# Splitting eight chunks of FFN weights in the loop after attention

## The edit

All eight chunks are split in the loop after attention, one at the end of each turn. Chunk 7's low part stays after the routing. The two engines' loops become plain unrolled ones, so that each turn can name its chunk.

```diff
@@ -68,7 +68,6 @@
 PLACE = {item: i for i, item in enumerate(SEQ)}
 
 CHUNK = 1024
-SPLIT_AT = (9, 10, 11, 12, 14, 15)
 
 NS = (2 * B * N + E * (P - 1)) // P
 RING = 8
@@ -457,11 +456,7 @@
             for n in range(2, NP):
                 sp.wait_ge(s_ready, PLACE["scores", n - 2, NU - 1] + 1)
                 load(n, n % 2)
-                for j in range(2, 6):
-                    if n == SPLIT_AT[j - 2] + 2:
-                        sp.wait_ge(ff_split, j - 1)
-                        load_weights(j)
-            for j in (6, 7):
+            for j in range(2, 8):
                 sp.wait_ge(ff_split, j - 1)
                 load_weights(j)
             sp.wait_ge(an_done, 2 * BT)
@@ -681,21 +676,18 @@
                     square(i, NU * n + kk)
                 elif n:
                     values_hi(i, n)
-                if kind == "scores" and kk == 4 and n in SPLIT_AT:
-                    chunk_hi(SPLIT_AT.index(n))
                 if kind == "scores" and kk == OUT_AT[0]:
                     act.wait_ge(av_done, NU * n + HALF0_DONE + 1)
                     for s in range(2):
                         nc.scalar.activation(*y_copy(n, 0, s), ACT.Copy).then_inc(y_free[0], 1)
 
-            for j in (6, 7):
-                chunk_hi(j)
-            with act.Fori(0, BT) as t:
+            for t in range(BT):
                 for b in range(B):
                     act.wait_ge(at_ps, t * 2 + (b + 1) + 2)
 
                     act.wait_ge(o_ps, t * 2 + (b + 1))
                     nc.scalar.activation(aTh[b].rearrange("p a t -> p (a t)"), wide(b), ACT.Copy).then_inc(at_hi, 1)
+                chunk_hi(t)
             stddev(2)
             for c in range(CH):
                 act.wait_ge(xn_done, CH + c + 1)
@@ -885,8 +877,6 @@
                     low(g)
                     if kk == VALUES_LOW_AFTER and n + 1 < NP:
                         values_lo(PLACE["values", n + 1, None], n + 1)
-                    if kk == 8 and n in SPLIT_AT:
-                        chunk_lo(SPLIT_AT.index(n))
                     if n and kk == OUT_AT[1]:
                         evacuate(n - 1)
             evacuate(NP - 1)
@@ -946,10 +936,9 @@
                 residual(t, 1)
                 row_statistics(t, 1)
 
-            with v.Fori(0, BT // 2 - 1) as it:
-                for j in range(2):
-                    step_vector(it * 2 + j)
-            step_vector(BT - 2)
+            for t in range(BT - 1):
+                step_vector(t)
+                chunk_lo(t)
             attention_low(BT - 1, 1)
             for step_of in (gated, residual, row_statistics):
                 for b in range(B):
@@ -1035,8 +1024,7 @@
             link(nc.vector.tensor_tensor(used_f, used_f, tab[:, T_DUMP:T_DUMP + NS], ALU.mult))
             nc.vector.tensor_tensor(to_i, used_f, to_f, ALU.add).then_inc(idx_done, 1)
 
-            for j in (6, 7):
-                chunk_lo(j)
+            chunk_lo(7)
             v.wait_ge(exp_done, 1)
             link(nc.vector.tensor_tensor(rk, rk, cand, ALU.mult))
             link(nc.vector.tensor_reduce(out=mx[:], in_=rk, axis=AX.X, op=ALU.add))
```

## The program it belongs to

```python
q_f, k_f, k_enc_f = taylor_exp(q), taylor_exp(k), taylor_exp(k_enc)   # 1, x/2, x (x) x / (4 sqrt 2)
y1 = einsum('bhnm,bhme->bhne', tril(q_f @ k_f.T), v)
y2 = einsum('bhnm,bhme->bhne', q_f @ k_enc_f.T, v_enc)
out = (y1 + y2) / ((q_f * (k_enc_f.sum + cumsum(k_f))).sum(-1) + EPS)
x = x + ga * (out.reshape(B, N, H * HD) @ Wout.T)
h = layernorm(x) * (1 + cb) + sb
scores = h @ Wr + br                         # the best 2 of E = 8 experts
h1 = gelu(einsum('td,edp->etp', h, W1) + b1) # W1: 8 x 128 x 512
y  = einsum('etp,epd->etd', h1, W2) + b2     # W2: 8 x 512 x 128
x = x + gb * sum_of_the_two_chosen(weight * y)
```

## The kernel as it stood

| | |
|---|---|
| time, median of 3 | 542.04 us (541.9 to 542.44) |
| the profiled execution | 541.27 us, span 539.5 us |
| TensorE busy | 418.7 us, 78% of the span |
| VectorE busy | 408.6 us, 76% |
| ScalarE busy | 305.0 us, 57% |
| GpSimd busy | 240.2 us, 45% |

### Profiler output for the unedited kernel

The page is one execution under the profiler, slowest core; times in us unless marked ns, Lnnn a source line. Parts: engine busy times, 40 slices in busy tenths (PEclk is TensorE's granted clock), DMA queues, the critical chain, the costliest instruction groups (busy, mean ns, idle before and its releaser), DMA issues.

```text
span 539.5 us, 19878 instructions
## 1 busy us (share of the span) xinstructions
PE 418.7 (78%) x8165; PEld 329.4 (61%) x8165; DVE 408.6 (76%) x641; ACT 305.0 (57%) x455; POOL 240.2 (45%) x232
## 2 busy tenths in 40 slices
PE   2657799999999999999978968781323999888830
PEld 2323578777887777777766758671312776667630
DVE  5797789998899989999985958997884544434427
ACT  3545777887778888888757823340320544443422
POOL 2140345434544455345441457680006577777720
PEclk9988799999999999999997989995555999998975
DMA  8001411111111111222210110000201111111225
GB/s 275 15 5 42 141 35 33 40 37 36 37 42 43 37 36 39 69 75 76 79 44 2 43 40 1 0 2 1 78 1 34 37 51 52 50 47 55 47 93 165
DMA packets 22456, 27.42 MB, mean 51 GB/s; under 512 B 6787, under 2 KB 15363, under 8 KB 22245
## 3 DMA queue, kind: packets, MB, share of 16 engines
q1 hardware_dynamic: 19876, 21.09, 13.6%
q0 software_dynamic: 2496, 5.12, 3.2%
HBM read 13.14 MB, written 4.65 MB: 33 GB/s over the span
## 4 chain that ended last, share of the span: by engine, by line
PE 42%; DVE 23%; issue 11%; ACT 8%; POOL 7%; DMA 5%; SPq 2%; POOLq 0%; DVEq 0%; ACTq 0%
PE ps L1208 7%; PE ps L1193 6%; ACT arena L665 5%; PE ps L1209 5%; PE ps L1210 5%; DVE arena L866 4%; PE ps L1098 3%; POOL scratch_y L569 3%; PE ps L1242 3%; PE ps L1100 3%; PE ps L1099 3%; DMA C<-scratch_h,arena 2%; SPq L438 2%; POOL arena L514 2%; POOL C L556 2%
## 5 line engine op out<-in xcount | busy, mean ns | idle before, releaser
L514 POOL TENSOR_SCALAR_AFFINE_SELECT arena<-arena 128x256 f32<-128x256 f32 (+1 forms) x112 | 110.8, 1008 | 164.3 <-ACT arena L665 163.9
L866 DVE TENSOR_TENSOR arena<-arena 128x1024 f16<-128x1024 f32 x128 | 160.2, 1270 | 17.5 <-POOL arena L514 11.3
L665 ACT ACTIVATE arena<-ps,sqb 128x1024 f32<-128x1024 f32 x128 | 135.4, 1113 | 20.3 <-PE ps L1229 18.1
L1208 PEld LDWEIGHTS ps<-arena 128*128 128x128 bf16 x896 | 82.5, 97 | 30.1 <-issue 24.5
L1208 PE MATMUL ps<-arena 128*128 128x65 f16 x896 | 96.2, 195 | 1.6 <-DVE arena L866 1.0
L1209 PE MATMUL ps<-arena 128*128 128x64 f16 x896 | 95.4, 196 | 0.0
L1210 PE MATMUL ps<-arena 128*128 128x65 f16 x896 | 94.7, 193 | 0.0
L720 ACT ACTIVATE arena<-ps,b1s 128x128 f32<-128x128 f32 x156 | 44.5, 368 | 75.5 <-PE ps L1100 75.5
L1210 PEld LDWEIGHTS ps<-arena 128*128 128x128 f16 x896 | 84.1, 100 | 0.0
L1209 PEld LDWEIGHTS ps<-arena 128*128 128x128 bf16 x896 | 84.1, 98 | 0.0
L556 POOL DMA_INDIRECT C<-scratch_h,arena x39 | 41.4, 1061 | 53.8 <-DVE arena L1030 42.2
(11 more groups left out here) (236 smaller groups left out, 1302.7 us busy)
## 6 DMA issues: line engine op xcount, KB each, us to landing
arena<-w_dram SPq DMA_DIRECT2D x8, 512.0 KB, 3.7
arena<-w2h SPq DMA_DIRECT2D x64, 32.0 KB, 2.3
arena<-w2l SPq DMA_DIRECT2D x64, 32.0 KB, 2.0
C<-scratch_y SPq DMA_DIRECT2D x4, 384.0 KB, 6.5
xs<-x_dram SPq DMA_DIRECT2D x4, 256.0 KB, 3.6
arena<-wvT_dram SPq DMA_DIRECT2D x1, 1024.0 KB, 8.1
arena<-w1h SPq DMA_DIRECT2D x32, 32.0 KB, 2.0
arena<-w1l SPq DMA_DIRECT2D x32, 32.0 KB, 2.0
```

The source lines that it names most:

```text
L514: return nc.gpsimd.affine_select(out=ap, in_=ap, compare_op=ALU.is_ge, fill=0.0, base=0, pattern=[[0, ap.shape[1]], [1, P]], channel_multi ...
L665: nc.scalar.activation(A32[g % A_BUFS], Sb[i % S_BUFS], ACT.Square, bias=sqb[:, 0:1], scale=SQ_SCALE).then_inc(sq_done, 1)
L866: nc.vector.tensor_tensor(Alo[g % A_BUFS], a, hi, ALU.subtract).then_inc(lo_done, 1)
L1208: mm(y, hi[rows, off:off + P], vv[:, 0:HD + 1], start=first and m == 0, stop=True, skip_group_check=True)
```

## On the chip

Run time went down by 1.2%.

The changed kernel takes 534.62 us (533.83 to 537.39, 4 runs) beside 541.97 us of the kernel before (539.97 to 542.44, 4 runs): ratio 0.988, 95% interval 0.9836 to 0.9925. So it is faster, by 1.2%, which is clear of noise and small. The profiled execution took 535.27 us, with a span of 533.5 us.

The account below looks back on a forecast made before the run. The prediction took attention as bound by TensorE and VectorE together, and VectorE as close to full in the loop after it. Sum: 542.0 - 11.0 + 8.4 = 539.4 us; it predicted 539.3, between 534.5 and 544.5.

Parts of the forecast that it names:

- Attention: Attention without its six splits: five at 0.54 us and one at 8.34 leave the path, about 11 us less.
- The loop with the subtractions: Loop after attention: seven turns each get a VectorE subtraction of 1.22 us, counted as 7 at 1.2, 8.4 us more.
- ScalarE's copies and the loads: Loop after attention: ScalarE has gaps for its 1.05 us, and chunks loaded two turns ahead land in time; nothing added.
- The strongest way to the other side: Loop: each subtraction also waits out a 1.91 us normalisation, 22 us, 553 in all, 546 at half; slower had chance 0.20.
- Routing: Stretch behind the routing: one split leaves, freeing 1.2 us of VectorE where TensorE is not waiting for it, so 0.

## Review

### Why the prediction was right on the side and the range, and wrong in two of its terms

**The main cause, outright.** The change gains 11.0 us in attention, mostly by ending one wait for loads, and 7.15 us by unrolling the loop after attention, and gives back about 14 us there for the splits (the copy on ScalarE and the subtraction on VectorE that make a chunk's high and low part). With nothing but both loops unrolled, the kernel took 533.45 us beside 540.59; with nothing but the waiting split moved, 533.41 us. Each of these alone is worth as much as the whole change.

**The time itself, said to be 539.3 us: in the range by 0.12 us.** The kernel was said to gain 2.7 us and gained 7.35, to 534.62 us, where the range began at 534.5. That it fell inside is luck: two terms of the sum were wrong with opposite signs, and 2.46 us of the difference between the two traces lie where the programs do the same work.

**Attention, said to give 11.0 us: right in the sum.** From the evacuation of the ninth pair of heads to that of the last it went from 115.30 to 104.27 us, 11.03 less. The prediction read pairs with a split as 0.54 us longer than plain ones and one as 8.34 us longer; with four splits kept in attention, it took 0.53 more for each. With the waiting split alone moved behind the landing of its loads, attention was 6.55 us shorter, so that one wait is the larger part, somewhat less than the 8.34 - 0.54 = 7.8 us of the prediction. The six splits, placed so, cost 4.48 us more than none, where six at 0.54 are 3.2; the two misses cancel. ScalarE stood 5.2 us. TensorE did nothing from 282 to 284 us, its granted clock was 0.50 (1.2 GHz) from 286 to 290, and it was 1.00 again from 292; over the pair it averaged 0.86, and 1.00 with the split moved.

**Unrolling, not in the sum at all: wrong, by 7.15 us.** The prediction took the loops' new form as a means for naming the chunk. It had seen that a residual was held up behind GpSimd, but not that a small shift of its start could end that. Unrolling alone brought the loop from 54.68 to 47.53 us; with VectorE's unrolled alone it was 49.51. The reason is an order of two engines. The residual is a VectorE sum of two tensors in SBUF, 0.29 us when free. In the kernel before, where its address is in a register, it started 0.43 us after its addend (the product that it adds), at 336.09 us, when GpSimd's normalisation had started at 335.87; it then lasted 1.84 us. Unrolled, it started 0.32 us after its addend, at 336.01, just ahead of GpSimd at 336.05, and lasted 0.29. With both loops unrolled and eight tiny memsets put between each residual and its wait, the loop took 55.0 us again and the kernel 540.4 beside 540.05. The sixteen residuals took 16.4 us in the kernel before, 6.8 us unrolled and 18.1 us with the memsets.

The Trainium skill, "SBUF — State Buffer", section "Who interferes with whom", says that a VectorE instruction with two SBUF inputs contends with a GpSimd instruction that reads SBUF, that the port pair they share is an exclusive lock, and that the order of issue decides who blocks. The traces agree: residuals that start 0.04 us or more ahead of a normalisation, with none under way, last 0.27 to 0.29 us, and one that starts 0.06 us behind it lasts 1.99 us and ends 0.15 us after it. Within 0.03 us the traced starts don't tell the winner: with VectorE's loop alone unrolled, of two residuals that start 0.03 us behind, one lasts 0.28 us and the other 2.03.

**The loop with the subtractions, said to cost 1.2 us each: wrong by the size.** The term of 7 x 1.2 = 8.4 us measured 12.9 us: the changed kernel's loop takes 61.67 us, and 48.80 us with the seven subtractions left out, 1.84 each. ScalarE's copies and the loads add about 1.3 us more, where the prediction had 0. The cause is VectorE's own time. It is busy 49.64 us of the changed kernel's loop and 36.31 without the subtractions, and its idle time hardly differs, 12.0 and 12.5 us. Of the seven subtractions five lasted 1.21 us. Two started 0.2 and 0.3 us after a GpSimd operation, and lasted 2.78 and 2.90 us (VectorE's rows are those of line 864; line 534 is a normalisation, line 579 a part of the split of a bias):

```profile
327.87 1.91 POOL L534 TENSOR_TENSOR arena<-C,arena 128x1024 f32 x1 [0.18 <-issue]
328.08 2.78 DVE L864 TENSOR_TENSOR w2l<-arena,w2h 128x1024 f16<-128x1024 f32 x1
...
355.41 2.12 POOL L579 TENSOR_TENSOR C<-C 1x1024 f16<-1x1024 f32 x1
355.71 2.90 DVE L864 TENSOR_TENSOR w2l<-arena,w2h 128x1024 f16<-128x1024 f32 x1
```

The residuals took 9.8 us in all, and 7.1 without the subtractions. So the term lacked two things: the held-up subtractions, 3.3 us over 1.21 each, and 2.7 us of residuals that were held up again; with 7 x 1.21 = 8.5 us of plain work that is 14.4 us, less some overlap of neighbouring instructions.

GpSimd waits too. These are normalisations of the changed kernel, beside the 1.91 us that they take alone (timeline; the second row holds two):

```profile
317.93 2.74 POOL L534 TENSOR_TENSOR arena<-C,arena 128x1024 f32 x1 [0.63 <-PE ps L1285]
322.78 4.91 POOL L534 TENSOR_TENSOR arena<-C,arena 128x1024 f32 x2 [2.11 <-PE ps L1285]
```

The first starts at 317.93 behind a subtraction that runs from 317.69 to 318.90. That this costs the loop anything is not shown: the chain of work that ended last stays on VectorE from 314 to 330 us, and normalisations are 3.3 us of it in the loop with the subtractions and without. The granted clock in the loop is 0.88 with the subtractions and 0.93 without; what that took was not measured apart.

**The two errors nearly cancel.** The loop was forecast to grow by 8.4 us and grew by 6.99: 14.1 of cost less 7.15 of gain. That the forecast of the loop was near is luck. **The strongest way to the other side**, in which each subtraction waits out a normalisation of 1.91 us, held for one of seven; one more waited out another GpSimd operation, of 2.12 us.

**Routing, said to give 0: right.** The stretch from the last addend to TensorE's first transpose of gathered rows took 45.79 us before and after, though VectorE had one subtraction less in it.

**What is left open.** Attention, loop and experts account for 3.5 us in the traces; the medians differ by 7.35, with an interval of 0.75% to 1.64%, 4.1 to 8.9 us. In the two traces 2.46 us lie ahead of the first split, where the program does the same work: VectorE's first evacuation starts at 77.5 us in the one and 75.0 in the other, and the granted clock from 30 to 60 us was 0.76 and 0.83. In the seven other kernels, which change nothing there, it came between 74.2 us (granted clock 0.89) and 77.5 us (0.77). Whether the change has a part in it, no run here shows.

### What to carry to other kernels

A transfer that an in-order engine must wait for belongs behind that engine's urgent work: ScalarE's 5.2 us behind loads cost attention 6.55 us, and four units (of the nine of a pair) later the same split met no wait. Where VectorE adds two SBUF tensors beside a GpSimd operation on SBUF, compare the starts of the two, not their lengths: a start 0.1 us earlier, without the register work ahead of a 0.29 us addition, was worth 5.2 us with VectorE's loop unrolled and 7.15 with ScalarE's too. When a diff moves work and also rewrites the loop that holds it, time the rewriting alone, since two large effects of opposite sign can hide in a small sum.

### What the runs showed that I had not expected

- The loop has two rhythms with the same work in it: turns of 4.84 to 6.66 us, 5.9 in the mean, or a steady 4.77 us after the first ones. About 0.1 us in the start of one small instruction chooses between them.
- Small memsets on VectorE are nearly free in a row (eight take 0.12 us together, one 0.059). Two of them inside a wait that was there cost nothing: the loop took 47.56 us with them and 47.53 without. Between the wait and the dependent instruction they cost far more than themselves, 7.5 us for 2.0 us of work.
